# Order of ScalarE's and VectorE's work in one attention step: last squares, split of the next tile, statistics

### Which function is being tuned?

```python
def attention(x, ctx):                       # 16 query heads, 4 key/value heads, head size 128
    q = (layernorm(x) @ Wq + bq)             # 4096 x 2048
    k = (ctx @ Wk + bk); v = (ctx @ Wv + bv) # 4096 x 512 each
    q = rmsnorm(q, qn_w); k = rmsnorm(k, kn_w)
    scores = einsum('bhsd,bhed->bhse', q, k) / sqrt(128) + mask   # inside a sequence of 64
    probs = softmax(scores)
    return einsum('bhse,bhed->bhsd', probs, v).reshape(...) @ Wo
x = x + tanh(g_xattn) * attention(x, ctx)
x = x + tanh(g_ffn) * moe_ffn(layernorm(x))  # 8 experts, top 2, and a shared expert
```

### Which lines change?

In each step, ScalarE's squares of query bank 4 (`squares(t, 4)`, four activations of 128x128 with a read of the accumulator each) move from behind the first pair of `ot_h` copies to ahead of them. The copy `xc_h` of the next tile (`x_highs(t + 1)`) moves from behind the logits copy and the squares to directly behind the first pair of `ot_h` copies. On VectorE, the statistics of tile t+2 move from behind the first pair of `ot_l` subtractions to ahead of it. Nothing is added or taken away.

```diff
--- before.py
+++ after.py
@@ -444,20 +444,20 @@
                     squares(t, 3)
                 if has(t, -1):
                     probs_high(t, 1)
+                if has(t, 0):
+                    squares(t, 4)
                 if isinstance(t, int) and t == 0:
                     act.wait_ge(gate_turned, 1)
                     act.activation(gate_t[:, :, :], yb[:, 0:KC * (NE + 1)].rearrange("p (k n) -> p k n", k=KC),
                                    ACT.Copy).then_inc(gate_split, 1)
                     act.activation(tanh_g[:, :], kept["gates"][:, :], ACT.Tanh).then_inc(gates_done, 1)
                 for u in range(2):
+                    if u == 1 and has(t, 1):
+                        x_highs(t + 1)
                     if u == 1 and has(t, -2):
                         act.wait_ge(lg_done, t - 1)
                         act.activation(logits[:, bass.ds(t - 2, 1), :], yb[:, 0:NE + 1].unsqueeze(1), ACT.Copy
                                        ).then_inc(lg_taken, 1)
-                    if u == 1 and has(t, 0):
-                        squares(t, 4)
-                    if u == 1 and has(t, 1):
-                        x_highs(t + 1)
                     if has(t, -1):
                         for b in range(2):
                             act.wait_ge(pv_done[b], t * 2 + (u - 1))
@@ -635,9 +635,9 @@
                         add_bias(t, 5)
                     if u == 0 and isinstance(t, int) and t == 0:
                         norm_weights()
+                if has(t, 2):
+                    x_statistics(k + 1, p, t + 2)
                 for u in range(2):
-                    if u == 1 and has(t, 2):
-                        x_statistics(k + 1, p, t + 2)
                     if u == 1 and has(t, 1):
                         x_lows(t + 1)
                     if has(t, -1):
```

### Where does the old version spend its time?

The page is one execution under the profiler, slowest core; times in us unless marked ns, Lnnn a source line. Parts: engine busy times, 40 slices in busy tenths (PEclk is TensorE's granted clock), DMA queues, the critical chain, the costliest instruction groups (busy, mean ns, idle before and its releaser), DMA issues. The chain is left out here.

```text
span 1147.0 us, 27434 instructions
## 1 busy us (share of the span) xinstructions
PE 1083.2 (94%) x8498; PEld 957.9 (84%) x8499; DVE 829.9 (72%) x1718; ACT 680.5 (59%) x2324; POOL 685.8 (60%) x881
## 2 busy tenths in 40 slices
PE   4899999999999999999999999849999999998996
PEld 3698898888889888888888888737877999997886
DVE  6888888888887887888788888547444666654665
ACT  5667766776776677677677767422244555553231
POOL 3677876777777778778778767432775000004773
PEclk9899999999999999999999999869999999999999
DMA  8011211121121111112112111064676444444763
GB/s 307 24 44 48 69 56 47 52 70 47 42 80 42 47 60 62 47 42 80 42 47 65 58 39 45 27 192 150 210 261 205 129 138 134 131 143 152 234 193 104
DMA packets 103152, 113.72 MB, mean 99 GB/s; under 512 B 10169, under 2 KB 90434, under 8 KB 102722
## 3 DMA queue, kind: packets, MB, share of 16 engines
q1 hardware_dynamic: 89666, 87.89, 24.4%
q0 software_dynamic: 6144, 16.79, 4.4%
q10 hardware_dynamic: 7296, 8.46, 2.4%
HBM read 62.76 MB, written 50.33 MB: 99 GB/s over the span
## 5 line engine op out<-in xcount | busy, mean ns | idle before, releaser
L399 ACT ACTIVATE sq_junk<-qk 128x128 bf16<-128x128 f32 x640 | 188.9, 298 | 55.8 <-DVE qk L541 55.6
L1206 POOL DMA_INDIRECT ex_all<-sorted_y,slot x64 | 68.4, 1069 | 179.7 <-DMA sorted_y<-raw_p 160.5
L343 POOL TENSOR_TENSOR rnorm<-meansq,neg_half 128x4 f32<-128x4 f32 x160 | 161.5, 1010 | 12.6
L62 PE MATMUL yb<-wo_h,ot_h 128*128 128x256 f32 x512 | 155.2, 303 | 0.0
L64 PE MATMUL yb<-wo_h,ot_l 128*128 128x256 f32 x512 | 144.6, 282 | 0.0
L63 PE MATMUL yb<-wo_l,ot_h 128*128 128x256 f32 x512 | 144.5, 282 | 0.0
L348 POOL TENSOR_TENSOR qk<-qk,rnorm 128x512 f32<-128x512 f32 x128 | 133.2, 1040 | 10.0
L528 DVE TENSOR_TENSOR qt_l<-turn,qt_h 128x512 f16<-128x512 f32 x128 | 85.6, 689 | 63.4 <-ACT qt_h L489 63.2
L399 ACT ACTIVATION_READ_ACCUMULATOR sq_junk<-qk 128x1 f32 x640 | 121.2, 189 | 0.0
L325 POOL TENSOR_TENSOR probs<-probs,row_max 128x512 f32<-128x512 f32 x64 | 68.9, 1076 | 83.8 <-DVE row_max L565 83.8
L541 DVE TENSOR_TENSOR qk<-work,bias 128x512 f32<-128x512 f32 x160 | 105.9, 678 | 16.4 <-PE work L64 16.4
(11 more groups left out here) (217 smaller groups left out, 3458.1 us busy)
## 6 DMA issues: line engine op xcount, KB each, us to landing
sorted_x<-zeros SPq DMA_DIRECT2D x32, 288.0 KB, 2.7
raw_p<-sorted_x SPq DMA_DIRECT2D x36, 256.0 KB, 2.8
sorted_y<-raw_p SPq DMA_DIRECT2D x36, 256.0 KB, 2.2
xt<-in_x_dram SPq DMA_DIRECT2D x32, 128.0 KB, 2.1
ct<-in_ctx_dram SPq DMA_DIRECT2D x32, 128.0 KB, 2.2
xr<-in_x_dram SPq DMA_DIRECT2D x32, 128.0 KB, 2.0
x_scratch<-x SPq DMA_DIRECT2D x32, 128.0 KB, 1.7
x_scratch<-xn SPq DMA_DIRECT2D x32, 128.0 KB, 1.8
```

Of the source, the lines that this page charges most:

```text
L62: eng.matmul(out, stat_hi, mov_hi, start=first, stop=False)
L343: pool.tensor_tensor(rnorm[:, s], meansq[:, s], neg_half[:, s], ALU.pow).then_inc(rn_ready, 1)
L399: ins_ = act.activation(sq_junk[:, col:col + HD], qk[:, col:col + HD], ACT.Square, scale=1.0 / QK_GAIN, accum_out=sumsq[:, 4 * j + h:4 * j ...
L1206: pool.indirect_dma_start(picked[:, t, s, :], None, sorted_y, bass.IndirectOffsetOnAxis(ap=slot[:, s, t:t + 1], axis=0)).then_inc(y_in[n], 16)
```

### What were the times without the change?

| | |
|---|---|
| time, median of 3 | 1148.74 us (1146.87 to 1148.87) |
| profiled execution | 1148.74 us, span 1147.0 us |
| mean granted TensorE clock | 0.978 of full speed |
| PE busy | 1083.2 us (94%) |
| DVE busy | 829.9 us (72%) |
| ACT busy | 680.5 us (59%) |
| POOL busy | 685.8 us (60%) |
| from 100 to 700 us: PE, DVE, ACT, POOL busy | 600.00, 496.94, 429.10, 457.88 us |

### What happened to the run time?

New time over old: 1.0119, so slower.

The changed kernel took 1162.07 us (median, 1160.5 to 1163.75) against 1148.8 us for the kernel before on the same chip: a ratio of 1.0119, 95% interval 1.0102 to 1.0138, so 13.3 us slower. The profiled execution of the changed kernel has a span of 1161.9 us.

The account below looks back on a forecast made before the run. TensorE was taken to set the pace; 0.9 us lost at the output product less 0.2 to 0.25 regained, about 0.65 us in each of 31 tiles, added 20 us to 1148.7: 1168.5 us, between 1157 and 1175.

Parts of the forecast that it names:

- TensorE sets the pace and two waits count: Attention pass: TensorE's matmuls run almost without a gap; the output product's wait for ot_l and bank 1's for xc_l matter.
- The squares delay the output product by 0.9 us: First eight heads' output product: squares take 1.19 us against a 0.30 us ScalarE gap, so it starts 0.9 us late.
- The wait for `xc_l`, 0.20 to 0.25 us, falls away: Turn of the first query heads: TensorE arrives about 0.7 us later, xc_l ends as before, giving back 0.2 to 0.25 us.
- The statistics on VectorE cost nothing: VectorE ahead of ot_l: the moved statistics, about 0.6 us, fall into its wait for ot_h and cost nothing.
- Nothing further down recovers the delay: After both waits: GpSimd's softmax chain hangs on TensorE's scores and shifts with them, so about 0.65 us per tile stays.
- The other side: Squares hide in ScalarE's waits, the output product stays on time, 31 x 0.2 = 6 us saved, 1142.5 us; chance of faster 0.05.

### Why was the prediction right, and which term was too large?

The main cause: the four squares that ScalarE now does ahead of the `ot_h` copies (the high parts of the attention output) make these late, the subtractions `ot_l` on VectorE (the low parts) follow, and TensorE, which was never shown idle there, waits for `ot_l` ahead of the output product in every tile. Moving the squares alone took 1163.48 us against 1149.02 (ratio 1.0125, 1.010 to 1.015), as much as the full change did with 1162.07 against 1148.8 (1.0119, 1.0102 to 1.0138). In both kernels the output product starts 0.64 us later in the step than before (0.61 us in the step that is compared below), and a tile takes 22.61 us instead of 22.18.

Point by point:

- **TensorE sets the pace and two waits count (output product for `ot_l`, turn of query bank 1 for `xc_l`).** Right for this change: what happens at these two places gives 0.39 of the 0.42 us a tile. It is not the whole list. With only `xc_h` moved, or only two of the squares, TensorE comes to the turn of the last query bank before GpSimd has normalised that bank, and that wait takes back part of the gain.
- **The squares delay the output product by 0.9 us.** The mechanism was right, the size was not: it is 0.61 us in the step compared, 0.64 us on average. This is the mis-sized term, and with it the sum: 0.65 us a tile and 20 us were forecast, 0.42 us a tile and 13.3 us measured. The premise that failed is that this place has no slack. Two things were left out of it. First, ScalarE's free time ahead of `ot_h` was read from the idle of the row, 0.30 us, but its next instruction can start 0.1 us before the end that the row before shows: squares behind `pt_h` start after 0.49 us, not after 0.60. So `ot_h` came 0.77 us late (0.90 to 1.67 us after `pt_h`), and the free time was 0.41 us. Here the Trainium skill, "Perfetto Trace Analysis", section "DVE / Act Engine Instruction", says that the reported end is the acknowledgement of the writes, while the next instruction may begin its fetch once execution is over; the trace agrees with the overlap of 0.1 us. Second, part of the distance between the end of `ot_l` and TensorE's load lay unused: it was 0.19 us before, and after the change it is 0.05 and 0.11 us by turns. The forecast carried it along as if it were fixed. `ot_l` ended 0.75 us late; less 0.14 that is the 0.61 us of the step compared, and less 0.08 the 0.67 us of the next. With only two of the four squares moved, `ot_h` was 0.18 us late and the load 0.06 us on average; the gain at `xc_l` stood against it, and the kernel took 1146.45 against 1147.06 us (ratio 0.9977 to 1.0003), which can't be told from no change. With three the load was 0.35 us late and the ratio 1.0047 (1.0029 to 1.0065). So at the output product hardly anything is paid for the first 0.5 us of squares (0.41 and about 0.11), and 0.29 us for each square beyond.
- **The wait for `xc_l`, 0.20 to 0.25 us, falls away.** Right. By the distance of starts it was 0.24 us: with `xc_h` alone moved, the turn came 0.24 us earlier. That kernel was 4.5 us faster (0.9956, 0.9939 to 0.9972) and not 7, since only 0.15 us a tile was kept: at the turn of the last query bank, which waits for GpSimd's normalising, TensorE was only 0.07 us ahead of the kernel before. The forecast that `xc_l` would end as early as before was too cautious: it ended 0.41 us earlier in the step. That brought nothing, as TensorE came later still.
- **The statistics on VectorE cost nothing.** Right where the squares make `ot_h` late, as in the full change: VectorE still waited 0.13 to 0.24 us for `ot_h` behind them. Moved alone they made the kernel slower (1.0037, 1.0019 to 1.0056), because `ot_h` was then on time and `ot_l` was not. With the statistics and `xc_h` moved and the squares left, the ratio was 1.0044 (1.0027 to 1.0061), as with the statistics alone, so the gain of `xc_h` doesn't add to the cost of another part: the later wait hides it.
- **Nothing further down recovers the delay.** Right in the outcome. Averaged over 26 steps the turn of bank 1 is 0.39 us late and the tile 0.42 us longer; most of the 0.03 us between them comes at the wait for the second layer norm, which grew from 7.9 to 8.4 us in 27 tiles. The reason given, that GpSimd's work shifts with TensorE's, doesn't hold for its normalising of the last query bank: that is done 8.59 us after the start of the step's second `pt_h` copy, against 8.58 us before, and the turn of this bank is only 0.35 us late. But by the scores that follow it the delay is 0.39 us again.
- **The other side** (squares hidden in ScalarE's waits, 1142.5 us) did not happen, for the reason given: the gap is too short. For two of the four squares the gap and the spare time behind `ot_l` together nearly are long enough.

The forecast of 1168.5 us was 6.4 us high, inside 1157 to 1175 us.

### What carries over to other kernels?

When an engine does the last step before the busiest engine's next work, nothing may be put ahead of that step beyond the free time in front of it: count this free time from start to start, and add the spare time between its result and the moment the consumer gets there. A small copy that releases a wait is worth moving alone; how much of the gain stays is set by the next producer that the consumer then meets (0.25 us won at the wait, 0.15 us kept in the tile). Put together with work that delays another wait of the same consumer, its gain is gone, and the costs of two delays behind each other aren't summed either. Test the parts of such a reordering one by one, for their effects don't add.

### What was not expected of the hardware?

Four squares on ScalarE, each an activation of 0.29 to 0.30 us with a read of the accumulator of 0.19 us beside it, follow each other at 0.29 to 0.30 us and not at the sum of 0.49 us: the reads overlap, so the busy time of these two groups adds up to more than the time they take. Two of the four in the changed kernel:

```profile
347.46 0.30 ACT L399 ACTIVATE sq_junk<-qk 128x128 bf16<-128x128 f32 x1
347.67 0.19 ACT L399 ACTIVATION_READ_ACCUMULATOR sq_junk<-qk 128x1 f32 x1
347.76 0.30 ACT L399 ACTIVATE sq_junk<-qk 128x128 bf16<-128x128 f32 x1
347.96 0.19 ACT L399 ACTIVATION_READ_ACCUMULATOR sq_junk<-qk 128x1 f32 x1
```
